# A graph network's last layer: 328 of its 808 edge columns fetched by TensorE with one-hots after a second sort, 480 gathered by GpSimd

**Trace summary.** The page is one execution under the profiler, slowest core; times in us unless marked ns, Lnnn a source line. Parts: engine busy times, 40 slices in busy tenths (PEclk is TensorE's granted clock), DMA queues, the critical chain, the costliest instruction groups (busy, mean ns, idle before and its releaser), DMA issues.

```text
span 5799.3 us, 63329 instructions
## 1 busy us (share of the span) xinstructions
PE 3154.0 (54%) x18816; PEld 1832.7 (32%) x18817; DVE 3777.5 (65%) x4849; ACT 1812.7 (31%) x2589; POOL 3830.9 (66%) x2520
## 2 busy tenths in 40 slices
PE   1322222222215667774336777799999954444444
PEld 1322222222212222223332222344444544433343
DVE  5799888988849989996998999211211043333333
ACT  1000000000014469995446999300111131111112
POOL 0488888888888889998888999600000057777775
PEclk6555555555558789996558999899999965555555
DMA  9522222222249943435994343677566622222223
GB/s 409 170 1 1 1 1 1 1 1 1 1 87 352 345 112 103 108 92 181 320 315 112 102 108 97 202 274 276 199 231 230 238 62 68 68 68 68 67 69 57
DMA packets 468233, 753.53 MB, mean 130 GB/s; under 512 B 285071, under 2 KB 366014, under 8 KB 430506
## 3 DMA queue, kind: packets, MB, share of 16 engines
q1 hardware_dynamic: 298152, 694.94, 35.6%
q0 software_dynamic: 163840, 54.71, 9.9%
q10 hardware_dynamic: 6146, 2.68, 0.2%
HBM read 569.33 MB, written 163.52 MB: 126 GB/s over the span
## 4 chain that ended last, share of the span: by engine, by line
PE 24%; DVE 23%; issue 18%; POOL 17%; DMA 12%; ACT 3%; ACTq 2%; SPq 1%; POOLq 1%; DVEq 1%
PE PS L692 18%; POOL edge_weight_and_count L635 15%; DVE tiles L1616 7%; DVE feature_major L1556 5%; DMA tiles<-message_table,gather_index 4%; DMA tiles<-edge_weight_and_count 4%; DVE tiles L1609 3%; DMA copies_then_records<-edge_count 3%; PE PS L1024 3%; DVE tiles L1792 2%; DVE tiles L1789 2%; POOL tiles L666 1%; PE PS L816 1%; DVE tiles L1799 1%; ACTq L1106 1%
## 5 line engine op out<-in xcount | busy, mean ns | idle before, releaser
L656 POOL DMA_INDIRECT sorted_edges<-record_slot,place_slot x784 | 1630.1, 2079 | 276.4 <-issue 230.0
L666 POOL DMA_INDIRECT tiles<-message_table,gather_index x808 | 827.7, 1024 | 1187.3 <-DMA message_table<-feature_major 941.2
L635 POOL DMA_INDIRECT edge_weight_and_count<-weight_and_count,target x784 | 1234.0, 1574 | 450.7 <-issue 244.7
L692 PE MATMUL PS<-tiles 128*64 128x392 f32 (+2 forms) x4008 | 751.3, 472 | 827.5 <-DVE tiles L1792 384.9
L692 PE MATMUL PS<-tiles,node_major 128*128 128x448 f32 (+1 forms) x2100 | 810.9, 546 | 10.6 <-ACT node_major L1085 10.6
L736 PE MATMUL PS<-consts,key_slot 128*128 128x128 f32 x798 | 198.1, 427 | 1026.1 <-DVE target L1431 1022.6
L1616 DVE SCALAR_TENSOR_TENSOR tiles<-tiles,copies_then_records 128x1568 f32<-128x1568 f32 (+1 forms) x400 | 698.6, 1781 | 12.8 <-ACT tiles L1190 12.2
L1556 DVE SCALAR_TENSOR_TENSOR feature_major<-tiles,s,feature_major 128x1600 f32<-128x1600 f32 (+3 forms) x384 | 679.8, 1846 | 35.8 <-ACT tiles L1146 35.4
L692 PEld LDWEIGHTS PS<-tiles 128*64 128x64 f32 (+2 forms) x4008 | 268.7, 136 | 1187.0 <-DVE tiles L1616 400.6
L1799 DVE TENSOR_TENSOR tiles<-PS,tiles 128x512 f32<-128x512 f32 x202 | 139.7, 692 | 709.0 <-DMA tiles<-message_table,gather_index 705.8
L692 PEld LDWEIGHTS PS<-tiles,node_major 128*128 128x128 f32 (+1 forms) x2100 | 400.5, 193 | 398.6 <-issue 382.6
(11 more groups left out here) (270 smaller groups left out, 3700.9 us busy)
## 6 DMA issues: line engine op xcount, KB each, us to landing
tiles<-edge_weight_turned SPq DMA_DIRECT2D x72, 1568.0 KB, 7.5
tiles<-edge_count SPq DMA_DIRECT2D x72, 1568.0 KB, 7.4
tiles<-edge_weight_and_count SPq DMA_DIRECT2D x48, 1600.0 KB, 8.7
edge_weight_and_count<-feature_major SPq DMA_DIRECT2D x48, 1568.0 KB, 39.3
copies_then_records<-edge_count SPq DMA_DIRECT2D x192, 392.0 KB, 3.1
tiles<-edge_weight_and_count SPq DMA_DIRECT2D x48, 1536.0 KB
edge_weight_turned<-copies_then_records SPq DMA_DIRECT2D x48, 768.0 KB, 4.9
tiles<-sorted_types SPq DMA_DIRECT2D x101, 192.0 KB, 3.0
```

The source lines that it names most:

```text
L635: nc.gpsimd.indirect_dma_start(out=edge_d, out_offset=bass.IndirectOffsetOnAxis(ap=idx[:, s, a:a + 1], axis=0), in_=pay[:, s, a, :], in_of ...
L656: nc.gpsimd.indirect_dma_start(out=rec_d, out_offset=bass.IndirectOffsetOnAxis(ap=place_slot[:, s, a:a + 1], axis=0), in_=rec_slot[:, s, a ...
L666: nc.gpsimd.indirect_dma_start(out=msg[:, s, a, :], out_offset=None, in_=table_d, in_offset=bass.IndirectOffsetOnAxis(ap=gs[:, s, a:a + 1] ...
L692: return nc.tensor.matmul(out_ap, lhsT, rhs, start=start, stop=stop)
```

**Old kernel.**

| what | before |
|---|---|
| time, median of 3 runs | 5805.42 us (5802.5 to 5806.83) |
| profiled execution | 5801.01 us, span 5799.3 us |
| TensorE busy (share of the span) | 3154.0 us (54%) |
| VectorE | 3777.5 us (65%) |
| ScalarE | 1812.7 us (31%) |
| GpSimd | 3830.9 us (66%) |
| granted TensorE clock, mean of the profiled run | 0.707 |
| gathers of the last layer | 808, busy 827.7 us |

**Reference program.**

```python
def _L3_gnn_ref(x, edge_index, edge_type, edge_emb_W, msg_W, msg_b, upd_W, upd_b, ln_g, ln_b):
    src, dst = edge_index[0], edge_index[1]
    et = edge_emb_W[edge_type]
    m_in = jnp.concatenate([x[src], et], axis=-1)
    m = jax.nn.relu(m_in @ msg_W.T + msg_b)
    agg = jax.ops.segment_sum(m, dst, num_segments=x.shape[0])
    deg = jax.ops.segment_sum(jnp.ones_like(dst, dtype=x.dtype), dst, num_segments=x.shape[0])
    agg = agg / jnp.clip(deg, 1.0)[:, None]
    out = agg @ upd_W.T + upd_b
    ...
```

**Patch.** The first sort stays. The first 480 columns are gathered as before. The records of the other 328 are sorted again, by pair of target tile and source tile, into 960 columns that each have one target tile and one source tile. Their places are counted and ranked with products on TensorE during the first two Lanczos sweeps, and the 328 scatters are GpSimd's, after that. In the last layer a round has three gathered columns and six of the second kind. For these six TensorE fills PSUM with the type term plus a one-hot of source lanes times the source tile's 128 rows, which lie in SBUF, ScalarE takes relu of it into SBUF, and TensorE multiplies by the one-hot of target lanes. All type terms and fetched rows of a round go through one PSUM area of 384 columns, in three parts. The first sort's records are loaded at an earlier point, by GpSimd's queue. The diff, cut to its core:

```diff
+ROUNDS = 160
+GA, GB2 = 3, 6
+NA, NB = GA * ROUNDS, GB2 * ROUNDS
+MC = NCH - NA
+PAIR = GA + GB2
+RING = 4
...
+            pool.wait_ge(S("places_made"), 2)
+            for g in range(MC // 8):
+                if g >= 2:
+                    pool.wait_ge(S(f"records_sorted{g % 2}"), 8 * EC + 16 * 8 * (g // 2))
+                for c in range(8 * g, 8 * g + 8):
+                    nc.gpsimd.indirect_dma_start(
+                        out=part_d, out_offset=bass.IndirectOffsetOnAxis(ap=place2_i[:, c:c + 1], axis=0),
+                        in_=rec[:, NA + c, :], in_offset=None, bounds_check=TP * RW2 - 1).then_inc(S(f"records_sorted{g % 2}"), 16)
...
+            for i in range(ROUNDS):
+                if i >= RING:
+                    pool.wait_ge(S("scattered"), i - RING + 2)
+                for a in range(GA):
                     nc.gpsimd.indirect_dma_start(
+                        out=msg[i % RING][:, a, :], out_offset=None, in_=table_d,
+                        in_offset=bass.IndirectOffsetOnAxis(ap=rec[:, i * GA + a, 0:1], axis=0)).then_inc(S(f"gathered{i % RING}"), 16)
...
+            def count_columns():
+                for i in range(NT):
+                    last = mm(SM[0:COPIES, 0:MC], marker(i), marks[i], i == 0, i == NT - 1)
...
+            def rank_round(t, b):
+                mm(SM[:, 0:MC], upto_b[:, :], marks[i], True, False)
+                mm(SM[:, 0:MC], picked[:, i, 0:1].to_broadcast([COPIES, TP]), base_parts, False, True).then_inc(S("spare_results_made"), 1)
...
+            def scatter(messages, u, first, at):
+                for c in range(GA):
+                    last = nc.tensor.matmul(flat[:, bass.ds(at[c], TP)], messages[:, c, :], hot[u][:, first + c, :],
+                                            start=False, stop=False, skip_group_check=True)
+                return last
...
+            def fill(u, half, at):
+                for c in range(GA):
+                    out_ap = filled[:, c * TP:(c + 1) * TP]
+                    type_term(out_ap, u, GA + half * GA + c, False)
+                    last = nc.tensor.matmul(out_ap, src_hot[u][:, half * GA + c, :], NMf[:, bass.ds(at[c], D)],
+                                            start=False, stop=True, skip_group_check=True)
+                last.then_inc(S("blocks_filled"), 1)
+
+            def message_round(i, u, first):
+                at = offsets(i)
+                pe.wait_ge(S("hots_made"), i + 1)
+                if not first:
+                    pe.wait_ge(S("blocks_bent"), i * 3)
+                for c in range(GA):
+                    last = type_term(filled[:, c * TP:(c + 1) * TP], u, c, True)
+                last.then_inc(S("blocks_filled"), 1)
+                if not first:
+                    scatter(bent_ring[(2 * u + 3) % RING], (u + 3) % RING, 2 * GA, at[9:12])
+                pe.wait_ge(S("blocks_bent"), i * 3 + 1)
+                fill(u, 0, at[0:3])
+                if not first:
+                    pe.wait_ge(S("messages_made"), i * 1)
+                    scatter(msg[(u + 3) % RING], (u + 3) % RING, 0, at[12:15])
+                pe.wait_ge(S("blocks_bent"), i * 3 + 2)
+                fill(u, 1, at[3:6])
+                scatter(bent_ring[2 * u % RING], u, GA, at[6:9]).then_inc(S("scattered"), 1)
...
+            for i in range(ROUNDS):
+                copy_type_sums(i)
+                if i:
+                    bend_gathered(i - 1)
+                bend_block(i, 0)
+                bend_block(i, 1)
...
+            def make_hots(i):
+                u = i % RING
+                if i >= RING:
+                    dve.wait_ge(S("scattered"), i - RING + 2)
+                v.tensor_tensor(hot[u], lane_row[:, :].unsqueeze(1).to_broadcast([TP, PAIR, TP]),
+                                lane[:, i, :].unsqueeze(2).to_broadcast([TP, PAIR, TP]), ALU.is_equal)
+                dve.wait_ge(S(f"types_in{u}"), 32 * (i // RING + 1))
+                v.tensor_scalar(type_hot[u][:, 0:GA, :].rearrange("p b n -> p (b n)"), type_rows[u], type_id, None, ALU.is_equal)
+                v.tensor_scalar(type_hot[u][:, GA:PAIR, :].rearrange("p b n -> p (b n)"), pair_rows[u][0:TYPE_ROWS, 0, :], type_id, None, ALU.is_equal)
+                v.tensor_scalar(src_hot[u].rearrange("p b n -> p (b n)"), pair_rows[u][:, 1, :], col("lane_id"), None,
+                                ALU.is_equal).then_inc(S("hots_made"), 1)
```

More of the change, by code:

```diff
@@ L325, in graph_layers @@
[L325 to L329, removed]
+        NMf = NM[:, :, :].rearrange("p t n -> p (t n)")
@@ new lines, in graph_layers @@
+        edge_words = edges[:, :, :].rearrange("p k c -> p (k c)")
+        code, place2, spare = (edge_words[:, k * MC:(k + 1) * MC].bitcast(F32) for k in range(3))
+        place2_i = edge_words[:, 0:MC]
+        spare_i = edge_words[:, 2 * MC:3 * MC]
+        in_p0 = NP // (MC // 2)
+        marks = [(P0[:, k * (MC // 2):(k + 1) * (MC // 2)] if k < in_p0 else
+                  edge_words[:, 3 * MC + (k - in_p0) * (MC // 2):3 * MC + (k - in_p0 + 1) * (MC // 2)]).bitcast(BF16) for k in range(NT)]
@@ new lines, in graph_layers @@
+        tile_row = tiles[0:TP, 3 * NP:3 * NP + MC]
+        tile_mask = tiles[0:TP, 3 * NP + MC:3 * NP + 2 * MC]
+        row_upto = tiles[0:COPIES, 3 * NP + 2 * MC:3 * NP + 2 * MC + COPIES]
+        column_count, column_base = (den[0:COPIES, k * MC:(k + 1) * MC] for k in range(2))
+        base_parts = edge_words[0:COPIES, 2 * MC:2 * MC + MC // 2].bitcast(BF16)
+        ranked = den[:, 0:MC]
+        even = smax[:, :, :].rearrange("p t h -> p (t h)")[:, 0:60].bitcast(BF16)
+        odd = d1[:, 0:61].bitcast(BF16)
@@ new lines, in graph_layers, with marker @@
+        picked_f = s1[0:COPIES, 0:NT]
+        picked = s1[0:COPIES, NT:2 * NT].bitcast(BF16).rearrange("p (t k) -> p t k", k=2)
+        pair_count, pair_base, pair_ahead, pair_chunks = (s8[0:COPIES, k * NT:(k + 1) * NT] for k in range(4))
+        pair_chunks_i = s2[0:COPIES, 0:NT].bitcast(I32)
+        row_total, row_base = s2[0:COPIES, NT:NT + 1], s2[0:COPIES, NT + 1:NT + 2]
+        def marker(i):
+            return odd[:, 25 - i:25 - i + COPIES] if i % 2 else even[:, 24 - i:24 - i + COPIES]
@@ new lines, in graph_layers, with ring @@
+        ring_words = PAIR * TP + GB2 * TP + PAIR * TP // 2
+        def ring(s, first, n):
+            return tiles[0:TP, s * ring_words + first:s * ring_words + first + n]
+        hot = [ring(s, 0, PAIR * TP).rearrange("p (b n) -> p b n", n=TP) for s in range(RING)]
+        src_hot = [ring(s, PAIR * TP, GB2 * TP).rearrange("p (b n) -> p b n", n=TP) for s in range(RING)]
+        type_hot = [ring(s, (PAIR + GB2) * TP, PAIR * TP // 2)[0:TYPE_ROWS].bitcast(BF16).rearrange("p (b n) -> p b n", n=TP)
+                    for s in range(RING)]
@@ L567, in _, with rows_to @@
-            for i in range(3):
+            def rows_to(rows, n, first):
+                whole = n // TP
+                sp.dma_start(rows[0:whole * TP, :].rearrange("(b c) p -> c b p", c=TP),
+                             turned_types[:, first:first + whole, :]).then_inc(S("types_out"), 16)
+                sp.dma_start(rows[whole * TP:, :], turned_types[0:n - whole * TP, first + whole, :]).then_inc(S("types_out"), 16)
+            sp.wait_ge(S("spare_results_read"), NT + 2 + len(STAGED))
+            rows_to(types_d, NA, 0)
@@ L568, in _ @@
+            sp.wait_ge(S("h3_ready"), 1)
+            for i in range(RING):
                 load_types(i)
-            for b in range(CH):
+            for b in range(CH - 1):
                 sp.wait_ge(S("msg_x_copied"), b + 1)
[L571 to L574, removed]
+                sp.dma_start(table_d[4 * b * TP:4 * (b + 1) * TP, :].rearrange("(t p) n -> p t n", p=TP),
+                             NM[:, 4 * b:4 * b + 4, :]).then_inc(S("table_out"), 16)
@@ L575, in _ @@
+            sp.wait_ge(S("msg_x_copied"), CH)
+            sp.dma_start(table_d[(NT - 1) * TP:, :], NM[0:TL, NT - 1, :]).then_inc(S("table_out"), 16)
+            for i in range(RING, ROUNDS):
+                sp.wait_ge(S("hots_made"), i - RING + 1)
                 load_types(i)
@@ L673, in _ @@
[L673 to L682, removed]
+            for s in range(2):
+                pool.wait_ge(S(f"records_sorted{s}"), 8 * EC)
@@ new lines, in _ @@
+            for s in range(2):
+                pool.wait_ge(S(f"records_sorted{s}"), 8 * EC + 16 * 8 * ((MC // 8 + 1 - s) // 2))
+            pool.wait_ge(S("lanczos_out"), CH)
+            pool.nop(nofuse=True)
+            nc.gpsimd.dma_start(P1[:, 0:2 * NB].bitcast(I32),
+                                part_d.rearrange("(p c) k -> p c k", p=TP)[:, 0:NB, :].rearrange("p c k -> p (c k)")).then_inc(S("records_loaded"), 16)
+            pool.wait_ge(S("table_out"), 16 * CH)
+            pool.nop(nofuse=True)
@@ L769, in turn_group @@
                     pe.wait_ge(S("group_copied"), NG * k + g)
+                for sem, n in spare_read.get((k, g), ()):
+                    pe.wait_ge(S(sem), n)
```

(176 more changed lines are left out.)

225 lines of the change are left out of this document (117 added, 108 removed).

**Forecast.** The prediction took TensorE to bound the last stage in place of GpSimd's gathers: 5,805 - 200 for the stage + 25 for the second sort = 5,630, plus 10 for jitter, gives 5,640 us, between 5,530 and 5,780.

**After the run.** New time over old: 1.0272, so slower.

The kernel after takes 5960.65 us (median of 8 runs, 5957.66 to 5969.25) against 5803.54 us for the kernel before in the same comparison: ratio 1.0272, 95% interval 1.0261 to 1.0283. It is 157 us slower. The profiled execution has a span of 5964.3 us, 165 us more than the one of before.

The account below looks back on a forecast made before the run.

Parts of the forecast that it names:

- the gathers bound the last layer: Last stage before the change: 801 gathers of 1,024 ns plus about 0.3 us of issue each fill its 1,065 us.
- 480 of them fit in the new rounds: Last stage: 480 of 808 gathers stay, in 160 rounds of three, some 4 to 4.7 us a round.
- the bound moves to TensorE: Last stage after the change: TensorE, at 5.4 us a round, takes longer than GpSimd, VectorE or ScalarE.
- the size of its work: TensorE in a last-stage round: 15 f32 products at 0.27 us, 4.1 us, plus 0.7 us for nine type products.
- the 0.6 us a round for the hand-overs and the 15 loads: Last stage, each round: three hand-overs through one PSUM bank and loading 15 offsets cost TensorE 0.6 us.
- the clock would be granted: Last stage: TensorE, busy over 80% of the time, should run at the upper level, 2.4 GHz.
- The sum of the last layer: Last stage: 160 rounds of 5.4 us make 865 us, 200 us less than before.
- The setup of the second sort: Ahead of the last stage: TensorE's products, VectorE's placing tail and longer setup add 20 to 25 us.
- Its 328 scatters were free: During the matrix sweeps: about 430 us of scatters fit GpSimd's idle time and end before the last sweep needs them.
- the counting and ranking products: Second sort, on TensorE's path because TensorE is 96% busy there: some 10 us.
- The strongest way to the other side: Last stage: hand-over waits keep TensorE near the lower clock; round 9.2 us, stage 1,470, kernel 6,230; slower had chance 0.16.

**Why the prediction was wrong.**

The main cause: TensorE stands still ahead of nearly every round while 15 offsets are loaded into its registers. With the offsets as constants, and every product, transfer and wait kept, the kernel took 5480.27 us in place of 5960.65, which is 480 us less, and 311 us less than the kernel before, measured beside it (5791.54 us). In the trace a load takes 3.57 us in three of every four rounds and 1.58 us in the fourth, 3.06 us on average; some 1.1 us of it or more run under products still queued, and the rest is the pause. The rounds show where the time went: the pause ahead of a round went from 2.06 to none, 330 us in 160 rounds, and TensorE's own stretch from 5.41 to 4.53 us, 140 us, mostly because the clock went from 0.88 to 1.00.

- That the gathers bound the last layer and that 480 of them fit in the new rounds was right. In the kernel with constant offsets three gathers of 1.17 us and 0.3 us of issue each fill the 4.44 us round just as TensorE does.
- That the bound moves to TensorE was right, and so was the size of its work: 4.1 us for the f32 products and 0.7 us for the types were forecast, 4.64 us were measured at the upper clock level, hand-overs through PSUM included.
- The step that failed is the 0.6 us a round for the hand-overs and the 15 loads. The hand-overs cost almost nothing (with constant offsets TensorE was busy 300 of 300 us), for TensorE has scatter products to do meanwhile. The loads left a pause of 2.06 us on average. With nine values loaded it was 0.89 us (kernel 5633.5 us), with 15 loaded and one used 1.64 us (5837.11 us): about 0.2 us a value (the pause fell by 1.17 us on average for six values fewer, by 1.65 us in two of every four rounds), and some of the load runs under the last products. The kernel before loads eight values a turn as well, but its TensorE waited for gathered rows anyway, so none of the rows read before showed the price. Its trace has these loads, at 0.59 us each, and they would have misled too: at that rate 15 values would be 1.1 us, an estimate, where 3.06 us were measured. That was the thing to distrust: work hidden by a wait comes to light when the wait goes. The Trainium skill's page "Runtime: NRT & Kernel Launch" (section "Instruction fetch mechanics") puts a register load, there one of the runtime's, at about 200 ns a register even in bulk. The traces here, with loads from SBUF, agree only in part: 0.24 us a value in three of every four rounds, but 0.11 in the fourth and 0.07 in the kernel before. By the page's figure 15 values would be 3.0 us, an estimate that in place of the 0.6 us would have turned the forecast round.
- That the clock would be granted was half right. It rose to 0.88, with TensorE busy 863 of 1,192 us, and in the 72 rounds in which products fell to the lower level TensorE's own stretch took 6.0 to 7.4 us in place of 4.64. That is 0.77 us a round on average, 123 us in all. It came with the pauses: with nine values loaded, and TensorE busy 710 of 855 us, the clock was 1.00.
- The sum of the last layer, 865 us forecast and 160 x 7.465 = 1,194 us measured: of the 329 us too few, about 234 are the pause (2.06 against 0.6 us), 123 the clock, and 26 came back because the work was a little smaller than forecast.
- The setup of the second sort was put at 20 to 25 us and took 49. Its 328 scatters were free, as forecast (they end before 4,460 us, and nothing waits for them). The miss is VectorE's chain of small operations ahead of the counting products, which had to start after other VectorE work: in the first two sweeps TensorE waited some 29 us more for VectorE than before, 22.7 of them there in one piece; the counting and ranking products, put at 10 us, are left for some 16 us more.
- The strongest way to the other side, TensorE at the lower clock for want of work, was the right kind of loss for the wrong reason and far too large: the clock mattered as a consequence of the pauses, not of the hand-overs. That VectorE's one-hots were late, as the waits of the kernel after say for 230 us, fell too: with three of four compares left out the kernel took 5958.08 us, and the pause stayed.

**What to carry to other kernels.**

When an engine becomes the bound, look at everything in its stream that the profile doesn't count as busy, register loads above all, and price each: here 15 values a round cost 0.24 us each in three of four rounds, and the pauses they made cost the clock as well. Load them under a wait that exists anyway, or need fewer of them. Look for a record of such work in the trace even where no busy time counts it, and measure it there at the size that you will need: eight values in 0.59 us did not tell what 15 would take. And where a releaser in the list of waits ends at almost the same moment as the wait, count how many buffers it is ahead before you believe it.

**What the runs showed of the hardware that was not expected.**

- The pause depends on the place in the unrolled loop, because the load does. With 15 values a load took 1.58 us in the first of the loop's four rounds and 3.57 us in the others (pauses of 1.13 and up to 2.75 us); with nine it took 0.85 us in the third, which had no pause, and 2.17 us in the others. Counted in bytes of the list (four a value, 60 a round, the nine values 24 bytes into a round's 60), the quick loads are just those that start at a multiple of 16 bytes: 41 of 161 with 15 values and 40 of 161 with nine, without exception. In the kernel before all loads of eight values start so, and took 0.59 us:

```profile
L1012 PEldq TENSOR_LOAD <-tile_of_chunk x101: 587/591/787, 4691.3 to 5755.6; - x101
```

- That the start is the cause fits all three kernels but was not tested by itself: a list padded to 16 values a round, in which every load would start at a multiple of 16 bytes, was not run.
- Using a loaded value as an address costs far less than loading it: 14 uses less took 0.58 us from the long pause, 0.04 us each, while the load stayed at 3.57 us.
- A gather on GpSimd took 1,167 ns on average beside VectorE's four compares and 963 ns beside one, in rounds of the same length; in the timeline those that meet the 1,152-wide compare take about 1.47 us.
- Of a load's 3.57 us some 1.1 us or more run ahead, under the products still queued; that moving the load to an earlier place would hide the rest was not tried.
